# Sharing fc1's fourth pass between two blocks, and a reordered prologue, in a two-layer transformer kernel

### What is the reference?

```python
ada = silu(c) @ W_ada + b_ada                    # 6 modulation vectors per batch
shift_msa, scale_msa, gate_msa, shift_mlp, scale_mlp, gate_mlp = split(ada, 6)
h = layernorm(x) * (1 + scale_msa) + shift_msa
q, k, v = split(h @ W_qkv + b_qkv)
o = softmax(q @ k.T / 3) @ v                     # per head
x = x + gate_msa * (o @ W_proj + b_proj)
h = layernorm(x) * (1 + scale_mlp) + shift_mlp
x = x + gate_mlp * (gelu(h @ W_fc1 + b_fc1) @ W_fc2 + b_fc2)
```

### What does the change do?

The rest block is laid out twice, in rows 0 to 63 and again in rows 64 to 127, of fc1's weights and of its transposed activations. The fourth passes of blocks m and m+1 become two matmuls with 64 rows each, on the two halves of the array, issued ahead of the three full passes of m; block 4 has its own. Every even block waits for the banks of both blocks. In the prologue the ada columns go ahead of the first transposes, the scores of batch 1 ahead of the transposes of q for the exponentials, and filler matmuls (keep_warm) are fewer. GpSimd's pieces of the fc1 weights move from the prologue to slots 1, 2, 3, 5 and 7, and the memset of GE from slot 5 to slot 6. A mask column for the doubled rest arrives by two more loads.

```diff
 def low_rest(hs):
+    return hs[:, LO_R:LO_R + P].rearrange("p (k c) -> p k c", k=2)[:, :, 0:R]
 def high_rest(hs):
+    return hs[:, HI_R:HI_R + 6 * R].rearrange("p (k c) -> p k c", k=3)[:, :, 0:R]
...
 # sync
                 load_split(raw_1, w_fc1, l, F, raw_1_in)
+                load(raw_1[P // 2:P // 2 + w_fc1.shape[1] - P, 1, 0:F], w_fc1[l, P:, :], raw_1_in)
...
             load_qkv(0)
+            for k in range(2):
+                load(marks_twice[k * P // 2:(k + 1) * P // 2, :], marks[0:P // 2, :], low_in)
...
 # gpsimd
+            FC1_PIECES = {1: (0, 0, None), 2: (1, 0, 3), 3: (1, 3, None), 5: (2, 0, 3), 7: (2, 3, None)}
 # low_part(q), gpsimd and vector, of the batches of the MLP:
+                    nc.gpsimd.tensor_tensor(low_rest(hs), h[:, P:C].unsqueeze(1).broadcast_to([P, 2, R]),
+                                            hs[:, P:C].bitcast(F32).unsqueeze(1).broadcast_to([P, 2, R]), ALU.subtract)
+                    nc.gpsimd.tensor_copy(high_rest(hs), hs[:, P:C].bitcast(F32).unsqueeze(1).broadcast_to(
+                        [P, 3, R])).then_inc(hs_lo, 1)
 # slot(l, i), behind the pieces of the qkv weights:
-                if l == 0 and i == 1:
-                    low_weights(0, 2, raw_1, w1[:, 0, :, :], MT * P, w1_hi, w1_ready, 0, 3)
-                if l == 0 and i == 2:
-                    low_weights(0, 2, raw_1, w1[:, 0, :, :], MT * P, w1_hi, w1_ready, 3)
-                if l == 0 and i == 5:
+                if l == 0 and i in FC1_PIECES:
+                    if i == 1:
+                        pool.wait_ge(low_in, 32)
+                    part, first, end = FC1_PIECES[i]
+                    low_weights(0, part, raw_1, w1[:, 0, :, :], MT * P, w1_hi, w1_ready, first, end)
+                if l == 0 and i == 6:
                     nc.gpsimd.memset(GE[:, :, MT - 1, :], 1.0).then_inc(pool_cleared, 1)
 # prologue
             inv_std(2)
-            pool.wait_ge(const_in, 16)
-            low_weights(0, 0, raw_1, w1[:, 0, :, :], MT * P, w1_hi, w1_ready)
             low_part(2)
-            low_weights(0, 1, raw_1, w1[:, 0, :, :], MT * P, w1_hi, w1_ready)
             slot(0, 0)
...
 # scalar, prologue: finish_ada(0) ahead of evac_ht(0, 0), high_weights(0) behind split_qkv(1),
 # finish_ada(1) ahead of high_weights(1), high_part(3) ahead of evac_q2(0)
...
 # tensor
+            def fc1_rest(l, g, m, blocks):
+                for at in range(blocks):
+                    r = slice(at * P // 2, (at + 1) * P // 2)
+                    nc.tensor.matmul(fc1_bank[(MT * g + m + at) % 4], w1[r, l, 2, (m + at) * P:(m + at + 1) * P],
+                                     HTM[r, g, 1, :], start=True, stop=False)
             def fc1(l, g, m):
                 k = MT * g + m
+                blocks = 2 if m % 2 == 0 and m + 1 < MT else 1
...
-                if k >= 4:
-                    pe.wait_ge(gelu_done, MT * NG * l + k - 3)
...
+                elif k >= 4 and m % 2 == 0:
+                    pe.wait_ge(gelu_done, MT * NG * l + k + blocks - 4)
+                if m % 2 == 0:
+                    fc1_rest(l, g, m, blocks)
-                pairs = ((0, 0), (0, 2), (1, 0), (2, 1))
+                pairs = ((0, 0), (0, 2), (1, 0))
 # prologue
             first_mods(1)
-            keep_warm(spare, 3)
+            ada_columns(0)
+            keep_warm(spare, 1)
             pe.wait_ge(ident_ready, 1)
             transpose_h(0)
-            ada_columns(0)
+            keep_warm(spare, 1)
...
-            keep_warm(b6, 2)
+            keep_warm(b6, 1)
+            pair_y(0, 0)
             transpose_q2(0, 0)
-            pair_y(0, 0)
             qkv(0, 2, 2, 2)
             pe.wait_ge(ada_ready, L)
-            keep_warm(b4, 3)
+            keep_warm(b4, 1)
```

More of the change, by code:

```diff
@@ L81, in dit_two_blocks @@
         neg_low = sb("neg_low", [P, 1])
+        marks_twice = sb("marks_twice", [P, P + 1])
+        low_twice = marks_twice[:, P:P + 1]
+        neg_low_twice = sb("neg_low_twice", [P, 1])
         table = sb("table", [P, 1])
@@ L116, in dit_two_blocks @@
         const_in = sem("const_in")
+        low_in = sem("low_in")
+        low_negated = sem("low_negated")
         cond_in = sem("cond_in")
@@ L194, in s1_bank, with low_rest, high_rest @@
             return S2 if b == 0 and half == 1 else S1
+        def low_rest(hs):
+            return hs[:, LO_R:LO_R + P].rearrange("p (k c) -> p k c", k=2)[:, :, 0:R]
+        def high_rest(hs):
+            return hs[:, HI_R:HI_R + 6 * R].rearrange("p (k c) -> p k c", k=3)[:, :, 0:R]
         def heads(ap):
@@ L292, in load_mod1 @@
                     sp.wait_ge(mul_done, B * (l - 1) + GB)
-                for k, (b0, b1) in enumerate(((0, 2), (2, 4), (4, B))):
-                    if l > 0 and b1 == B:
+                ranges = ((0, 2), (2, 4), (4, B))
+                for k in (1, 0, 2) if l == 0 else (0, 1, 2):
+                    if l > 0 and k == 2:
                         sp.wait_ge(mul_done, B * l)
-                    load_mods(MOD1, l, b0, b1, 0, mod1_in[k])
+                    load_mods(MOD1, l, ranges[k][0], ranges[k][1], 0, mod1_in[k])
             def load_mod2(l, pair):
@@ L356, in low_weights @@
                     for c in pieces:
-                        last = nc.gpsimd.tensor_scalar(split_lo[:, c], split_hi[:, c].bitcast(F32), low_row, 1.0,
+                        last = nc.gpsimd.tensor_scalar(split_lo[:, c], split_hi[:, c].bitcast(F32), low_twice, 1.0,
                                                        ALU.mult, ALU.mult)
@@ L360, in low_weights @@
                 elif part == 1:
-                    masks[0] += 1
-                    pool.wait_ge(masked, masks[0])
+                    if first == 0:
+                        masks[0] += 1
+                        pool.wait_ge(masked, masks[0])
                     for c in pieces:
@@ L400, in low_part @@
                 nc.gpsimd.tensor_tensor(hs[:, LO_A:LO_A + P], h[:, 0:P], hs[:, 0:P].bitcast(F32), ALU.subtract)
-                nc.gpsimd.tensor_tensor(hs[:, LO_R:LO_R + R], h[:, P:C], hs[:, P:C].bitcast(F32), ALU.subtract)
-                nc.gpsimd.tensor_copy(hs[:, HI_R:HI_R + R], hs[:, P:C].bitcast(F32)).then_inc(hs_lo, 1)
+                if q % (2 * B) < B:
+                    nc.gpsimd.tensor_tensor(hs[:, LO_R:LO_R + R], h[:, P:C], hs[:, P:C].bitcast(F32), ALU.subtract)
+                    nc.gpsimd.tensor_copy(hs[:, HI_R:HI_R + R], hs[:, P:C].bitcast(F32)).then_inc(hs_lo, 1)
+                else:
+                    nc.gpsimd.tensor_tensor(low_rest(hs), h[:, P:C].unsqueeze(1).broadcast_to([P, 2, R]),
+                                            hs[:, P:C].bitcast(F32).unsqueeze(1).broadcast_to([P, 2, R]), ALU.subtract)
+                    nc.gpsimd.tensor_copy(high_rest(hs), hs[:, P:C].bitcast(F32).unsqueeze(1).broadcast_to(
+                        [P, 3, R])).then_inc(hs_lo, 1)
             def add_residual(n, b):
@@ L454, in high_weights @@
             def high_weights(part, l, raw, w, n, arrived, hi):
-                act.wait_ge(arrived, 32 * (l + 1))
+                act.wait_ge(arrived, (48 if arrived is raw_1_in else 32) * (l + 1))
                 if part == 0:
@@ L618, in _ @@
             high_part(0)
+            finish_ada(0)
             evac_ht(0, 0)
-            finish_ada(0)
             high_part(1)
@@ L627, in _ @@
             copy_v(0)
-            high_weights(0, 0, raw_1, w1[:, 0, :, :], MT * P, raw_1_in, w1_hi)
             evac_q1(0)
@@ L631, in _ @@
             split_qkv(1)
+            high_weights(0, 0, raw_1, w1[:, 0, :, :], MT * P, raw_1_in, w1_hi)
+            finish_ada(1)
             high_weights(1, 0, raw_1, w1[:, 0, :, :], MT * P, raw_1_in, w1_hi)
-            finish_ada(1)
             evac_kt(1)
@@ L636, in _ @@
             evac_ht(2, 2)
+            high_part(3)
             evac_q2(0)
             split_qkv(2)
-            high_part(3)
             for l in range(L):
@@ L711, in low_part @@
                 nc.vector.tensor_tensor(hs[:, LO_A:LO_A + P], h[:, 0:P], hs[:, 0:P].bitcast(F32), ALU.subtract)
-                nc.vector.tensor_tensor(hs[:, LO_R:LO_R + R], h[:, P:C], hs[:, P:C].bitcast(F32), ALU.subtract)
-                nc.vector.tensor_copy(hs[:, HI_R:HI_R + R], hs[:, P:C].bitcast(F32)).then_inc(hs_lo, 1)
+                if q % (2 * B) < B:
+                    nc.vector.tensor_tensor(hs[:, LO_R:LO_R + R], h[:, P:C], hs[:, P:C].bitcast(F32), ALU.subtract)
+                    nc.vector.tensor_copy(hs[:, HI_R:HI_R + R], hs[:, P:C].bitcast(F32)).then_inc(hs_lo, 1)
+                else:
+                    nc.vector.tensor_tensor(low_rest(hs), h[:, P:C].unsqueeze(1).broadcast_to([P, 2, R]),
+                                            hs[:, P:C].bitcast(F32).unsqueeze(1).broadcast_to([P, 2, R]), ALU.subtract)
+                    nc.vector.tensor_copy(high_rest(hs), hs[:, P:C].bitcast(F32).unsqueeze(1).broadcast_to(
+                        [P, 3, R])).then_inc(hs_lo, 1)
             def low_weights_first():
```

(21 more changed lines are left out.)

### What does the profiler show before the change?

One profiled execution on the slowest core, in us unless ns is written; L12 is line 12 of the kernel. 1 busy time (PEld: TensorE's weight loads), 2 busy tenths in 40 slices (PEclk: granted clock), 3 DMA queues, 4 the chain that ended last, 5 costly groups with the idle time before them and its releaser, 6 DMA issues.

```text
span 176.8 us, 5028 instructions
## 1 busy us (share of the span) xinstructions
PE 160.7 (91%) x1821; PEld 131.2 (74%) x1821; DVE 115.6 (65%) x309; ACT 117.8 (67%) x236; POOL 94.4 (53%) x258
## 2 busy tenths in 40 slices
PE   7999989999999899969897998999999899979993
PEld 5667677777887678658675997887878677768893
DVE  6478668897798754435165888887988866343222
ACT  3247678899898776672565646888997776774220
POOL 8547876768616477745778343575653145640000
PEclk9999999999999999999998799999999999999999
DMA  5934913333235200063000000612330000000111
GB/s 139 289 127 134 305 30 79 94 104 80 94 100 133 71 6 0 2 183 133 0 0 0 6 0 6 173 37 69 104 98 7 0 4 0 4 0 19 34 36 51
DMA packets 10134, 12.15 MB, mean 69 GB/s; under 512 B 878, under 2 KB 9718, under 8 KB 10110
## 3 DMA queue, kind: packets, MB, share of 16 engines
q1 hardware_dynamic: 9790, 11.76, 22.8%
q10 hardware_dynamic: 320, 0.07, 0.2%
HBM read 11.01 MB, written 0.81 MB: 67 GB/s over the span
## 4 chain that ended last, share of the span: by engine, by line
PE 62%; DVE 15%; POOL 11%; issue 5%; ACT 4%; DMA 1%; POOLq 0%; DVEq 0%; ACTq 0%
DVE nm L748 9%; PE S L961 9%; PE bank L1093 9%; PE bank L1029 8%; PE S L1075 6%; PE bank L919 4%; PE bank L1058 4%; PE bank L929 4%; PE bank L908 3%; PE bank L1013 3%; PE bank L941 3%; PE S L952 2%; PE bank L1044 2%; PE bank L1103 2%; POOL HS L400 2%
## 5 line engine op out<-in xcount | busy, mean ns | idle before, releaser
L748 DVE TENSOR_REDUCE nm<-S 128x8 f32<-128x1024 f32 x32 | 38.9, 1219 | 3.3 <-PE S L952 2.8
L519 ACT ACTIVATE Pr<-S 128x1024 f32<-128x1024 f32 x32 | 32.9, 1027 | 6.4 <-PE S L961 5.9
L400 POOL TENSOR_TENSOR HS<-hf,HS 128x128 fp32r<-128x128 f32 x28 | 13.0, 466 | 39.1 <-ACT HS L471 39.1
L1075 PE MATMUL S<-HTM,w 128*128 128x512 f32 x80 | 23.1, 414 | 2.1 <-ACT GE L549 2.1
L1093 PE MATMUL bank<-w,GE 128*128 128x144 f32 (+1 forms) x160 | 23.4, 295 | 1.1 <-DVE HS L713 1.0
L961 PE MATMUL S<-Q2T,KT 32*128 32x128 f32 x256 | 21.1, 282 | 3.1 <-DVE nm L748 3.1
L961 PEld LDWEIGHTS S<-Q2T,KT 32*128 32x128 f32 x256 | 16.9, 185 | 9.1 <-ACT Pr L519 5.8
L1093 PEld LDWEIGHTS bank<-w,GE 128*128 128x128 f32 (+1 forms) x160 | 21.6, 195 | 2.1 <-ACT GE L549 1.5
L952 PE MATMUL S<-KT,Q1T 27*128 27x128 f32 x256 | 20.1, 288 | 0.0
L384 POOL TENSOR_TENSOR rstd<-veps,mhalf 128x1 f32<-128x1 f32 x32 | 17.7, 553 | 2.7
L1029 PE MATMUL bank<-Pr,V 128*32 128x128 f32 x512 | 17.5, 276 | 0.2 <-ACT Pr L519 0.2
(11 more groups left out here) (108 smaller groups left out, 333.3 us busy)
## 6 DMA issues: line engine op xcount, KB each, us to landing
MOD<-ada_scratch SPq DMA_DIRECT2D x12, 432.0 KB, 3.7
MOD<-ada_scratch SPq DMA_DIRECT2D x2, 864.0 KB, 6.3
wada<-in_w_ada SPq DMA_DIRECT2D x4, 216.0 KB, 4.5
raw<-in_w_fc SPq DMA_DIRECT2D x2, 288.0 KB
w<-in_w_fc SPq DMA_DIRECT2D x2, 288.0 KB
out_x<-X SPq DMA_DIRECT2D x8, 72.0 KB, 1.6
raw_q<-in_w_qkv SPq DMA_DIRECT2D x2, 216.0 KB
X<-in_x SPq DMA_DIRECT2D x1, 360.0 KB, 5.1
```

Source lines behind the costliest of these rows:

```text
L400: nc.gpsimd.tensor_tensor(hs[:, LO_A:LO_A + P], h[:, 0:P], hs[:, 0:P].bitcast(F32), ALU.subtract)
L519: nc.scalar.activation(Pr[:, half * HALF:(half + 1) * HALF], S2[:], ACT.Exp, scale=SCALE).then_inc(exp_done[half], 1)
L748: nc.vector.tensor_reduce(nm[:, n % 2, half * H // 2:(half + 1) * H // 2], s1_bank(b, half)[:].rearrange("p (h t) -> p h t", t=T), AX.X, A ...
L1075: last = nc.tensor.matmul(fc1_bank[k % 4], w1[:, l, w, m * P:(m + 1) * P], HTM[:, g, h, :], start=(s == 0), stop=(s == 3))
```

### How long did it take before?

| | us |
|---|---|
| median of 3 runs | 178.12 (177.76 to 178.22) |
| profiled execution, its own time | 178.66 |
| its span in the trace | 176.8 |
| TensorE busy (matmul) | 160.7 (91%) |
| ScalarE busy | 117.8 (67%) |
| VectorE busy | 115.6 (65%) |
| GpSimd busy | 94.4 (53%) |
| granted TensorE clock | 0.99 |

### What was expected?

Limits in turn: TensorE with VectorE's maxima in steady slots, GpSimd's chain at the layer turn, TensorE alone at the end. Sum: 178.1 - 1.2 (fc1) - 1.2 (prologue) + 1.8 (GpSimd) + 0.2 (wider low parts) = 177.7 us, range 176.3 to 178.9.

### Did it help?

Change in run time: +2.9%.

The kernel became slower: 182.76 us median (181.73 to 183.97, 4 runs) against 177.94 (176.49 to 178.22), a ratio of 1.029 with a 95% interval of 1.020 to 1.038. The forecast was 177.7 us, range 176.3 to 178.9, so time and direction both missed. Runs of one kernel differ here by up to 5.4 us, the longer ones mostly at a lower mean clock, so the clock is given beside the times; each ratio is to runs of the kernel before that were measured beside it (medians 177.94, 176.9 and 176.48 us), and leaves disturbed runs out.

A forecast was written before the change was run, and what follows sets the result against it.

The forecast's parts named there:

- The late jobs: Turn of the layers, GpSimd's chain: memset of GE (0.96 us) and two fc1 pieces (0.87 us) add +1.8 us.
- The shared fourth pass: fc1: a group goes from 20 passes to 18 at 0.23 us each; five of eight saved count, -1.2 us.
- The prologue: Prologue: GpSimd loses two fc1 weight pieces, batch 1's scores come earlier, filler matmuls are fewer; -1.2 us.
- The strongest way to the other side: Prologue: ada matmuls wait for weights and eat its gain, GpSimd's 2.0 us stay: 178.9 us; slower overall had 0.25.

### Why was the prediction wrong?

**Main cause: two GpSimd jobs put where its chain has no slack, and the half clock that their wait brought.** The change moved a memset (0.96 us) to slot 6 and the last two pieces of the fc1 weights (0.93 us) to slot 7 of layer 0. With only these two moved to a place in slot 6 where GpSimd idled 2.72 us, the ratio to the kernel before fell from 1.029 to 1.009, or about 3.5 us of 177; the 1.009 leaves out four of twelve runs, at 181.5 to 182.9 us. In the kernel with four full passes per block the same move took the ratio from 1.022 to 0.998, and there every run agrees: 180.24 to 182.17 us with the jobs late, 175.64 to 178.3 with them moved. The memset and the pieces were moved together, so their shares are not known. GpSimd's residual additions of batches 4 and 7 mark the turn of the layers, and the distance between them, in one profile of each kernel, shows what makes up the loss:

| kernel | residual add of batch 4, us | of batch 7, us | distance |
|---|---|---|---|
| before | 60.63 | 75.78 | 15.15 |
| after | 58.65 | 78.75 | 20.10 |
| after, filler matmuls in the idle stretch | 59.21 | 77.38 | 18.17 |
| after, the two jobs where GpSimd idles | 59.12 | 74.88 | 15.76 |
| full passes, the two jobs late | 58.74 | 78.66 | 19.92 |
| full passes, the two jobs where GpSimd idles | 58.95 | 74.31 | 15.36 |

The half clock is 20.10 - 18.17 = 1.9 us of it, the two jobs themselves 18.17 - 15.76 = 2.4 us, and 15.76 - 15.15 = 0.6 us is left for the rest, the shared passes among it. With full passes the jobs and the half clock together come to 19.92 - 15.36 = 4.6 us, so neither needs the shared passes. The 20.10 - 15.15 = 4.95 us stand against the 2.0 us by which the trace was ahead at batch 4, and the spans of the two profiles end 3.1 us apart.

**The late jobs: right mechanism, a term left out.** The prediction put 1.8 us on the memset and the pieces, on GpSimd's chain and ahead of the first fc1. They cost 2.4 us by the table, of which the filler matmuls may be 0.1 (with them the first fc1 started 0.24 us behind the late piece, without them 0.10). What the prediction left at nothing is what follows when TensorE stands still: it had waited 1.23 us for a transpose operand and 1.40 us for the late piece, busy for 1.08 of the 2 us up to 68, and then ran at a granted clock of 0.50, 1.2 GHz in place of 2.4, until about 74 us. With 1.5 us of filler matmuls in the second wait the clock stayed at 1.00, and the median fell from 182.76 to 180.42 us, the ratio from 1.029 to 1.023; that prices the half clock at 1.1 to 2.3 us. The Trainium skill, page "TensorE: Matmul & The Clock Gate", section "Why this matters for your kernels", warns against long idle gaps between bursts of matmuls, behind which the throughput drops in mid-kernel. The trace shows such a drop behind two gaps of 1.23 and 1.40 us.

**The shared fourth pass: this step failed outright.** The prediction took a group of fc1 from 20 passes to 18 at 0.23 us each, and booked -1.2 us. The two halves do run together, as two matmuls take 0.44 us and one takes 0.42. But the shared pass does not stream: it takes 0.44 us instead of 0.23, and three full passes behind it 0.90 instead of 0.70. So each change, from full to half height and back, adds about 0.2 us, an estimate from these four numbers, and one shared pass with both changes takes longer (0.44 + 0.20) than the two full passes that it replaces (0.47). Blocks 2 to 4 went from 2.80 to 3.35 us, and the one with no partner from 0.93 to 0.42 + 0.89 = 1.31. In the measured times, with full passes put back the kernel took 180.54 instead of 182.76 us (ratio 1.022 instead of 1.029), and with the GpSimd jobs out of the way the ratio fell from 1.009 to 0.998. So the passes cost 1.2 to 2.2 us where 1.2 were to be won. The weight loads show where the time goes. In the kernel after (the first two rows, near the end of layer 1) the load of the first full pass starts at 169.35 us, just ahead of the end of the shared pass at 169.42; in the kernel before (the last two rows) a load starts while full passes run, and the passes go at 0.23 us each:

```profile
168.91 0.51 PE L1101 MATMUL S<-HTM,w 64*128 64x512 f32 x2
169.35 1.23 PEld L1121 LDWEIGHTS S<-HTM,w 128*128 128x128 f32 x6 [0.25 <-issue]
...
166.12 0.95 PE L1075 MATMUL S<-HTM,w 128*128 128x512 f32 x3
166.21 0.65 PEld L1075 LDWEIGHTS S<-HTM,w 128*128 128x128 f32 x3
```

"TensorE: Matmul & The Clock Gate" of the Trainium skill, section "The mechanism", says that a weight load is pulled ahead of matmuls in flight when it goes to other row groups or to the background weight buffer. A shared pass uses all rows in two halves, so a load of full height has no other row groups behind it, which agrees with these rows; the loads that hide among full passes would then go by the second way. Why that way does not serve behind a shared pass no run here isolates, so this cause stays argued.

**The prologue: more in the trace, not seen in the time.** It was to bring 1.2 us, and the trace after is 2.0 us ahead behind the values of batch 5 in slot 6; the profiles of the six kernels tried, which share this prologue, are 1.5 to 2.0 us ahead there. Yet with the jobs out of the way and full passes, which leaves the prologue as the main part of the change, the time was 176.52 us and the ratio 0.998 (0.995 to 1.002), so at most 1.0 us. In that kernel's profile the lead over the profile before is 1.7 us at the residual of batch 4 in layer 0 and 1.2 us at the end (175.6 against 176.8). One profile of each is not enough to say what the prologue is worth, and this stays open.

**The strongest way to the other side** was that the ada matmuls wait for their weights and eat the prologue's gain, 178.9 us. That did not happen in this trace, which was 2.0 us ahead; the time was lost elsewhere, and by more.

### What carries over to other kernels?

Work is moved to an engine's idle time, not to the slot with the least work: between two instructions of GpSimd the same two jobs cost about 3.5 us more than in a gap that waited for another engine anyway, and at the end of another slot they only moved the wait. A wait of TensorE is priced with the half clock that may follow it, here 1.9 us on top of 2.4 in the traces. Two half-height matmuls side by side are not one full pass when full-height passes stand around them: measure the pair with its neighbours.

### What was not expected of the hardware?

- The halved clock also comes and goes between executions of one kernel. The kernel with full passes and the GpSimd jobs in slot 5 took 176.96 us at a mean clock of 1.00 in one run and 180.67 to 181.01 at 0.971 in three.
- A second place is the first slots of layer 1, where TensorE waits for GpSimd's low parts. In the kernel before, the clock was 0.84 from 92 to 98 us and 0.88 from 98 to 104 in the profiled execution. With full passes and the jobs in the idle place it was 0.57 from 94 to 98 us, and none of that kernel's ten runs had a mean clock under 0.99. With shared passes it could last longer, and four of twelve runs were at 0.971 to 0.972; the windows of one of them:

```profile
92.00:94.00 2.00, 1.40 (x7) 0.78 (x7) 1.50 (x4) 1.72 (x5) 1.55 (x3) 1.00 0.00 0
94.00:98.00 4.00, 3.54 (x28) 3.22 (x29) 2.23 (x4) 1.06 (x2) 2.75 (x8) 0.60 0.00 2
98.00:104.00 6.00, 6.00 (x31) 5.61 (x30) 3.41 (x7) 3.10 (x6) 0.78 (x3) 0.50 0.01 3
```

- A matmul of 64 rows and 512 columns with full-height passes behind it took 0.42 us alone and 0.44 us as a pair, against 0.23 for a full one in a stream.
